# Four linear-attention layers: k scaled ahead of v, tile 0's xhat on ScalarE, the pair swap and q's two products each in one instruction, no kr0 and no qp

### What is the reference?

```python
x = layernorm(x + L1_attn(x))                      # the stage that the change is in, x is 256 x 128 on each core

# L1_attn: H = 128, NH = 16 heads of 8, L = 4 layers
h = conv1d_grouped(gelu(conv1d_grouped(x)))        # two grouped convolutions, 5 taps
h = layernorm(h + x)
for i in range(4):                                 # linear attention
    q = gelu(h @ Wq[i] + bq[i]) + 0.21
    k = gelu(h @ Wk[i] + bk[i]) + 0.21
    v = h @ Wv[i] + bv[i]
    q_r, k_r = rope(q), rope(k)                    # rope(x) = x * cos + pairswap(x) * sin
    z = 1 / (q . mean_over_tokens(k) + 1e-6)       # per head
    kv = k_r^T v / n                               # per head
    h = layernorm(q_r kv * z + h) * g[i] + b[i]
f = gelu(h @ W1 + b1) @ W2 + b2
h = layernorm(f + h)
```

### Which lines change?

k and v are scaled by two instructions, k first, and the order over the tiles is k0 v0 k1 xhat1 v1. VectorE writes only the centred sum of tile 0 (`cen`), and ScalarE multiplies it with `rs` to make xhat of tile 0; the other engines' orders follow. The pair swap of k is one instruction with a reversed pair axis in place of two over the even and the odd columns. The cosine and the sine product of q are one instruction over 256 columns. kc and ks stand in one tile `kcs`, and both tiles of tokens enter kvm by two products each. den is made of one product with a single row (the 1e-6), one with a constant 0.21, and two with q's gelu as it is; the sum with 1e-6 on VectorE goes, and so do the GpSimd and ScalarE instructions that made `kr0` and `qp`. The declarations of the semaphore steps and the layout of the constants follow this and are left out.

```diff
+TO_KV = "k0 v0 k1 apply1 v1"
...
+    def turn_handed(m, act, vec, warm):
+        for t, (got, name) in enumerate(((act, "x0"), (vec, "apply1"))):
+            pe.wait_ge(got.sem, got.after(name))
+            nc.tensor.transpose(turn_bank[t][:, tile(t)], xhat[:, t, :], ident).then_inc(m.sem, 1)
+            if t == 0:
+                stay_warm(warm, 1)
...
         m, act, vec, pool = att_pe[i], att_act[i], att_vec[i], att_pool[i]
-        was_act = att_act[i - 1] if i else conv_act
+        was_act, was_vec = (att_act[i - 1], att_vec[i - 1]) if i else (conv_act, conv_vec)
         pe.wait_ge(q_scaled, i + 1)
         for t in range(T):
+            pe.wait_ge(was_act.sem, was_act.after(f"k{t}"))
+            mm = nc.tensor.matmul(kmean, kg[:, t, :], mean_of[:, 0:1], start=(t == 0), stop=(t == T - 1))
+            if t == T - 1:
+                mm.then_inc(m.sem, 1)
             pe.wait_ge(was_act.sem, was_act.after(f"nF{t}"))
             for n in range(2):
                 mm = nc.tensor.matmul(q_bank[t][:, tile(n)], q_w[:, i, tile(n)], nF[:, tile(t)], start=True, stop=True)
             mm.then_inc(m.sem, 1)
-            pe.wait_ge(was_act.sem, was_act.after(f"k{t}"))
-            mm = nc.tensor.matmul(kmean, kg[:, t, :], mean_of[:, 0:1], start=(t == 0), stop=(t == T - 1))
+        for t in range(T):
+            pe.wait_ge(vec.sem, vec.after(f"kcs{t}", 1))
+            if t == T - 1:
+                pe.wait_ge(was_vec.sem, was_vec.after(f"v{t}"))
+            nc.tensor.matmul(kvm_bank[:, 0:D], kcs[:, t, 0, :], kv_p[:, t, D:2 * D], start=(t == 0), stop=False)
+            mm = nc.tensor.matmul(kvm_bank[:, 0:D], kcs[:, t, 1, :], kv_p[:, t, D:2 * D],
+                                  start=False, stop=(t == T - 1))
         mm.then_inc(m.sem, 1)
-        pe.wait_ge(pool.sem, pool.after("kr0"))
-        nc.tensor.matmul(kvm_bank[:, 0:D], kr0[:], kv_p[:, 0, D:2 * D], start=True, stop=False)
-        pe.wait_ge(vec.sem, vec.after("k1", 2))
-        nc.tensor.matmul(kvm_bank[:, 0:D], kc[:, 1, :], kv_p[:, 1, D:2 * D], start=False, stop=False)
-        nc.tensor.matmul(kvm_bank[:, 0:D], ks[:, 1, :], kv_p[:, 1, D:2 * D], start=False, stop=True).then_inc(m.sem, 1)
+        pe.wait_ge(set_pool.sem, set_pool.after("z_eps"))
         pe.wait_ge(vec.sem, vec.after("kmh"))
-        for t in range(T):
-            if t == 0:
-                pe.wait_ge(pool.sem, pool.after("qp0"))
-            else:
-                pe.wait_ge(act.sem, act.after("qp1"))
-            nc.tensor.matmul(den[:, t * HEADS:(t + 1) * HEADS], qp[:, tile(t)], kmh[:], start=True, stop=True).then_inc(m.sem, 1)
+        nc.tensor.matmul(den, ones[0:1, :], z_eps[:], start=True, stop=False)
+        nc.tensor.matmul(den.rearrange("p (t h) -> p t h", t=T), c21[:], kmh[:].unsqueeze(1).to_broadcast([P, T, HEADS]),
+                         start=False, stop=False)
+        for t in range(T):
+            pe.wait_ge(act.sem, act.after(f"q{t}"))
+            mm = nc.tensor.matmul(den[:, t * HEADS:(t + 1) * HEADS], qg[:, t, 0, :], kmh[:], start=False, stop=(t == T - 1))
+        mm.then_inc(m.sem, 1)
         pe.wait_ge(vec.sem, vec.after("kvm"))
         for t in range(T):
-            if t == 1:
-                pe.wait_ge(vec.sem, vec.after("qs1"))
-            nc.tensor.matmul(o_bank[t][:, 0:D], qc[:, tile(t)], kvm[:], start=True, stop=False)
-            nc.tensor.matmul(o_bank[t][:, 0:D], qs[:, tile(t)], kvm[:], start=False, stop=True).then_inc(m.sem, 1)
+            pe.wait_ge(vec.sem, vec.after(f"qcs{t}"))
+            nc.tensor.matmul(o_bank[t][:, 0:D], qcs[:, t, 0, :], kvm[:], start=True, stop=False)
+            nc.tensor.matmul(o_bank[t][:, 0:D], qcs[:, t, 1, :], kvm[:], start=False, stop=True).then_inc(m.sem, 1)
...
             for t in range(T):
                 nc.tensor.matmul(down_bank[t][:, 0:D], ones[0:1, :], rows[0:1, ROWS["f_b2"]], start=True, stop=False)
-        turn(pe, m, xhat, turn_bank, vec, warm=q_bank[0])
+        if i + 1 < L:
+            turn_handed(m, act, vec, q_bank[0])
+        else:
+            turn(pe, m, xhat, turn_bank, vec, warm=q_bank[0])
     was_act = att_act[L - 1]
...
-    def handed(i, m, pe, vec):
-        if i < L:
+    def handed(i, m, pe, vec, pool):
+        if i == L:
             for t in range(T):
-                act.wait_ge(pe.sem, pe.after("sumT", t))
-                nc.scalar.copy(sumF[:, t, :], sum_turned[t]).then_inc(m.sem, 1)
+                act.wait_ge(pe.sem, pe.after("hT", t))
+                gained(i, t, turn_bank[t]).then_inc(m.sem, 1)
+            return
+        for t in range(T):
+            act.wait_ge(pe.sem, pe.after("sumT", t))
+            nc.scalar.copy(sumF[:, t, :], sum_turned[t]).then_inc(m.sem, 1)
         if 1 <= i < L - 1:
             keep_kv(i + 1)
-        for t in range(T):
+        act.wait_ge(vec.sem, vec.after("cen0"))
+        act.wait_ge(pool.sem, pool.after("rstd", 0))
+        nc.scalar.mul(xhat[:, 0, :], cen[:], rs[:, 0:1]).then_inc(m.sem, 1)
+        for t in range(T):
+            act.wait_ge(vec.sem, vec.after(f"k{t}"))
+            nc.scalar.activation(kg[:, t, :], kv_p[:, t, 0:D], ACT.Gelu).then_inc(m.sem, 1)
             act.wait_ge(pe.sem, pe.after("hT", t))
-            if i < L:
-                nc.scalar.copy(nF[:, tile(t)], turn_bank[t][:, tile(t)]).then_inc(m.sem, 1)
-            else:
-                gained(i, t, turn_bank[t]).then_inc(m.sem, 1)
-            if i < L:
-                act.wait_ge(vec.sem, vec.after(f"kv{t}"))
-                nc.scalar.activation(kg[:, t, :], kv_p[:, t, 0:D], ACT.Gelu).then_inc(m.sem, 1)
+            nc.scalar.copy(nF[:, tile(t)], turn_bank[t][:, tile(t)]).then_inc(m.sem, 1)
     keep_kv(0)
     keep_kv(1)
...
         m, pe = att_act[i], att_pe[i]
         was_act = att_act[i - 1] if i else conv_act
         for t in range(T):
-            act.wait_ge(pe.sem, pe.after("q", t))
-            for n, dst in enumerate((qg, qsg)):
-                nc.scalar.activation(dst[:, tile(t)], q_bank[t][:, tile(n)], ACT.Gelu,
+            act.wait_ge(pe.sem, pe.after(f"q{t}"))
+            for n in range(2):
+                nc.scalar.activation(qg[:, t, n, :], q_bank[t][:, tile(n)], ACT.Gelu,
                                      bias=q_bias[:, n * L + i:n * L + i + 1]).then_inc(m.sem, 1)
-                if (t, n) == (1, 0):
-                    act.wait_ge(m.sem, m.after("q1"))
-                    nc.scalar.activation(qp[:, tile(1)], qg[:, tile(1)], ACT.Identity, bias=offset[:, 0:1]).then_inc(m.sem, 1)
         for t in range(T):
             act.wait_ge(was_act.sem, was_act.after(f"nF{t}"))
             gained(i, t, nF).then_inc(m.sem, 1)
         split_tern(i + 1)
...
-    def kv_scaled_by(i, m, pe):
-        def kv(t):
+    def to_kv(i, m, pe, pool, parts, order):
+        def part(n, t):
+            dve.wait_ge(pool.sem, pool.after("rstd", t))
             dve.wait_ge(pe.sem, pe.after("kv", t))
-            nc.vector.scalar_tensor_tensor(out=kv_p[:, t, :], in0=kv_bank[t][:, 0:2 * D], scalar=rs[:, t:t + 1],
-                                           in1=kv_w[:, i, 2 * D:4 * D], op0=ALU.mult, op1=ALU.add).then_inc(m.sem, 1)
-        return kv if i < L else None
+            at = slice(n * D, (n + 1) * D)
+            nc.vector.scalar_tensor_tensor(out=kv_p[:, t, at], in0=kv_bank[t][:, at], scalar=rs[:, t:t + 1],
+                                           in1=kv_w[:, i, (2 + n) * D:(3 + n) * D], op0=ALU.mult, op1=ALU.add).then_inc(m.sem, 1)
+        def centre(t):
+            dve.wait_ge(m.sem, m.after(f"aggr{t}"))
+            nc.vector.tensor_scalar(cen[:], sums[t], mv[:, t, 0:1], None, ALU.subtract).then_inc(m.sem, 1)
+        steps = {**parts, **norm_parts(dve, m, sums, 1e-12, lambda t: dve.wait_ge(m.sem, m.after(f"sum{t}"))), "cen": centre,
+                 "k": lambda t: part(0, t), "v": lambda t: part(1, t),
+                 "apply": lambda t: norm_apply(dve, m, sums, xhat, pool, t)}
+        for n in f"{order} {TO_KV}".split():
+            steps[n[:-1]](int(n[-1]))
...
+        def in_pairs(v):
+            return v.rearrange("p (a b) -> p a b", b=2)
         def turned_k(t):
             dve.wait_ge(was_act.sem, was_act.after(f"k{t}"))
-            for odd in range(2):
-                nc.vector.scalar_tensor_tensor(out=ks[:, t, odd::2], in0=kg[:, t, 1 - odd::2], scalar=0.21, in1=sin_t[:, t, odd::2],
-                                               op0=ALU.add, op1=ALU.mult).then_inc(m.sem, 1)
-            nc.vector.scalar_tensor_tensor(out=kc[:, t, :], in0=kg[:, t, :], scalar=0.21, in1=cos_t[:, t, :],
+            nc.vector.scalar_tensor_tensor(out=kcs[:, t, 0, :], in0=kg[:, t, :], scalar=0.21, in1=turn_t[:, t, 0, :],
                                            op0=ALU.add, op1=ALU.mult).then_inc(m.sem, 1)
-        def turned_q(t, part):
-            dst, src, at, by = ((qc, qg, "q", "cosF"), (qs, qsg, "qsw", "sinF"))[part]
-            dve.wait_ge(act.sem, act.after(f"{at}{t}"))
```

(75 more changed lines are left out.)

### What did one profiled run look like?

The page is one execution under the profiler, slowest core; times in us unless marked ns, Lnnn a source line. Parts: engine busy times, 40 slices in busy tenths (PEclk is TensorE's granted clock), DMA queues, the critical chain, the costliest instruction groups (busy, mean ns, idle before and its releaser), DMA issues.

```text
span 137.8 us, 2539 instructions; the slowest of 8 cores (133.6 to 137.8 us)
## 1 busy us (share of the span) xinstructions
PE 122.0 (89%) x868; PEld 112.2 (81%) x868; DVE 96.6 (70%) x314; ACT 75.5 (55%) x189; POOL 46.8 (34%) x69
## 2 busy tenths in 40 slices
PE   7872799999949999998976999999999998899990
PEld 7861699879939999997974898787979796899980
DVE  0263337744897999976897747989999887798023
ACT  4415547184525749768781283777766570585130
POOL 5308803981395420023752411505050315000012
PEclk9998569999999999999997557999999999999999
DMA  4999991717599995000000000000000000000001
GB/s 125 175 328 333 344 292 44 200 45 210 107 328 270 332 307 194 0 0 2 0 2 0 5 0 0 2 0 0 5 2 0 0 5 0 0 0 0 5 0 38
DMA packets 2319, 12.75 MB, mean 93 GB/s; under 512 B 257, under 2 KB 513, under 8 KB 2050
## 3 DMA queue, kind: packets, MB, share of 16 engines
q1 hardware_dynamic: 2306, 12.59, 30.4%
HBM read 12.46 MB, written 0.13 MB: 91 GB/s over the span
## 4 chain that ended last, share of the span: by engine, by line
PE 60%; DVE 17%; DMA 6%; POOL 5%; issue 4%; ACT 4%; SPq 1%; POOLq 0%; DVEq 0%
PE bank L381 10%; PE bank L478 9%; PE bank L382 8%; PE bank L386 8%; DMA expert<-in_expert 6%; PE bank L625 4%; POOL rs L369 4%; PE bank L375 3%; PE bank L650 2%; DVE st L338 2%; DVE c1F L1123 2%; DVE hg L997 2%; DVE xhat L353 2%; PE bank L569 1%; PE bank L678 1%
## 5 line engine op out<-in xcount | busy, mean ns | idle before, releaser
L369 POOL TENSOR_TENSOR rs<-ve,minus_half 128x1 f32<-128x1 f32 x20 | 11.2, 561 | 55.9 <-DVE ve L346 55.7
L805 ACT ACTIVATE g<-bank,router 128x256 f32<-128x256 f32 x32 | 15.0, 473 | 15.3 <-PE bank L386 15.2
L1093 DVE SCALAR_TENSOR_TENSOR p<-bank,router,g 128x256 f32<-128x256 f32 x32 | 15.3, 480 | 11.2 <-ACT g L805 8.3
L1311 POOL TENSOR_TENSOR w1lo<-expert,w1hi 128x512 fp32r<-128x512 f32 x16 | 20.3, 1289 | 7.5 <-ACT w1hi L753 7.5
L381 PE MATMUL bank<-x1hi,w1hi 128*128 128x256 f32 x64 | 21.5, 336 | 0.4 <-ACT x1hi L761 0.4
L478 PE MATMUL bank<-expert,p 128*128 128x128 f32 x128 | 19.3, 274 | 0.0
L382 PE MATMUL bank<-x1hi,w1lo 128*128 128x256 f32 x64 | 18.6, 290 | 0.0
L386 PE MATMUL bank<-x1lo,w1hi 128*128 128x256 f32 x64 | 18.5, 289 | 0.0
L478 PEld LDWEIGHTS bank<-expert,p 128*128 128x128 f32 x128 | 16.8, 190 | 0.1
L391 PE MATMUL bank<-mean_of 128*128 128x128 f32 x90 | 14.4, 303 | 1.0 <-POOL euler L1294 1.0
L391 PEld LDWEIGHTS bank<-mean_of 128*128 128x128 f32 x90 | 13.3, 221 | 1.2 <-POOL euler L1294 1.0
(11 more groups left out here) (211 smaller groups left out, 304.8 us busy)
## 6 DMA issues: line engine op xcount, KB each, us to landing
expert<-in_expert SPq DMA_DIRECT2D x8, 768.0 KB, 9.0
tern<-in_tern SPq DMA_DIRECT2D x1, 2816.0 KB, 18.9
att_w<-in_att_w SPq DMA_DIRECT2D x1, 1536.0 KB, 11.4
late<-in_late SPq DMA_DIRECT2D x1, 887.5 KB, 16.0
router<-in_router SPq DMA_DIRECT2D x1, 264.0 KB, 5.3
first<-in_first SPq DMA_DIRECT2D x1, 256.0 KB, 2.9
second<-in_second SPq DMA_DIRECT2D x1, 256.0 KB, 3.1
out<-acc SPq DMA_DIRECT2D x2, 64.0 KB, 1.5
```

What stands on the lines that cost most here:

```text
L369: nc.gpsimd.tensor_tensor(rs[:, t:t + 1], ve[:, t:t + 1], minus_half[:, 0:1], ALU.pow).then_inc(steps.sem, 1)
L805: nc.scalar.activation(g[:, s % 2, :], gate_bank[s % 2][:, 0:N], ACT.Gelu_apprx_tanh, bias=router[:, at:at + 1]).then_inc(moe_gelu, 1)
L1093: nc.vector.scalar_tensor_tensor(out=p[:, e % 2, j, :], in0=up_bank[s % 2][:, 0:N], scalar=router[:, at:at + 1], in1=g[:, s % 2, :], op0=A ...
L1311: nc.gpsimd.tensor_tensor(w1lo[:, e % W1SETS, half], expert[:, e % SLOTS, EXPERT["w1"]][:, half], w1hi[:, e % W1SETS, half].bitcast(F32), ...
```

### How fast was the old version?

| what | value |
|---|---|
| time, median of 3 runs | 141.47 us (140.94 to 141.50) |
| the profiled execution | 139.61 us |
| its span on the slowest core, 0 | 137.8 us (cores: 133.6 to 137.8) |
| busy TensorE | 122.0 us, 89% |
| busy VectorE | 96.6 us, 70% |
| busy ScalarE | 75.5 us, 55% |
| busy GpSimd | 46.8 us, 34% |
| chain that ended last | TensorE 60%, VectorE 17%, DMA 6%, GpSimd 5% of the span |
| mean granted TensorE clock of core 0 | 0.938 of full |

### Faster or slower?

Run time went up by 3.6%.

The changed kernel takes 145.63 us, median of 4 runs (144.43 to 147.76), against 141.30 us for the kernel before (140.94 to 141.50); the ratio is 1.0365 with a 95% interval of 1.0286 to 1.0444. In some executions of every kernel the cores of one half of the chip show a lower granted clock and take some per cent longer: the ratio is taken without them and the medians with them, and the two medians give 1.031. The kernel is slower, as forecast, but by about twice the forecast's 2.1 us. The profiled execution of the change took 145.75 us, near its median; that of before took 139.61 us, 1.7 us under its own, so the two profiles stand further apart than the two kernels do.

A forecast was written before the change was run, and what follows sets the result against it. TensorE was taken to bound the four attention layers. Three layers at 0.6 us gave 1.8 us, layer 0 another 0.7 us, less 0.4 us for rough front estimates: about +2.1 us, so 143.6 us, range 141.4 to 145.0.

The forecast's parts named there:

- TensorE bounds the layers, and the change adds to it: Four attention layers: TensorE ends last, its pieces form an almost unbroken chain, and the change adds TensorE work.
- kvm ends about level, 0.05 us later: kvm: one more product, 0.22 us, against a removed wait of the kc product, 0.18 us late; ends 0.05 us later.
- The denominators put 0.4 us per layer on the path: Denominators: four products hold TensorE's weight path about 1.0 us, the old two 0.53; some 0.4 us lands on the path.
- The front costs 0.1 to 0.25 us, 0.15 taken: Layer front: tile 1's xhat stands behind cen, k0, v0 and k1, 0.1 to 0.25 us later; 0.15 entered the sum.
- Per layer 0.6 us: Each layer at full clock: 0.05 + 0.4 + 0.15 = 0.6 us, three layers 1.8 us.
- 0.4 us taken off the sum: Whole sum: 0.4 us deducted because the estimates for the front are rough.
- Layer 0 runs at half the clock, and the change costs 0.7 us more there: Layer 0, granted clock 0.54: three added products would cost 1.3 us, but the clock returns during the layer, so 0.7 us.
- The rest of the kernel stays as it was: Stages outside the attention layers: the prediction's sum has no term for them.

### Why the direction was right and the size was not

The kernel became slower, as forecast, because the change adds TensorE work on the path that bounds the four attention layers, and that is the main cause of the measured loss. But the forecast of 2.1 us was half of the 4.33 us measured: two terms of its sum were sized too low, 0.4 us was taken off without a row, and the stages outside the layers did not stay as they were. At the full clock the stretch from the convolutions to the small network grew from 31.63 to 34.54 us, by 2.91 us of the 4.33 us between the medians. Of that, 2.16 us are the denominators (with two products of q in place of the four the stretch was 32.38 us), and 0.70 us the new front of the layer, in which k is scaled ahead of v and tile 0's xhat goes through cen and ScalarE (with the old front it was 33.84 us); together 2.86 us.

- *TensorE bounds the layers, and the change adds to it.* Right. The chain of the changed kernel runs through TensorE from the turn of tile 1's xhat to o without a gap. Of the steps that went from the other engines, those of the denominators had ended in time before; those of k had cost TensorE 0.33 us of waiting inside kvm in a layer.
- *kvm ends about level, 0.05 us later.* Right within 0.1 us: from the end of xhat to the end of kvm it was 2.63 us before and 2.61 after. Three products with two waits took 0.99 us of the chain, four without a wait 0.89 us; the forecast had seen one of the two waits, and q and the mean of k ahead of them took 0.08 us more.
- *The denominators put 0.4 us per layer on the path.* This is the term that was mis-sized. It measured 0.55 us (a layer of 7.84 us with the four products against 7.29 us with the old two). The estimate gave all four products the pace of the old two. But one has a single row of weights between products of 128 rows, and TensorE starts its weight load 0.42 us after the last one instead of 0.21, and the next 0.34 us later. With the same sum over 128 rows a layer was 7.54 us, 0.30 us less for the same number of products. So four products of 128 rows cost 0.25 us more than two, less than the forecast, and the single row put 0.30 us on top. The Trainium skill, TensorEngine Tiling (Array Packing), Key Properties, says that a change of the tiling mode drains TensorE. The gaps on both sides of the one-row load, and their going with 128 rows, would agree with that; whether the one-row product is such a change no run here shows.
- *The front costs 0.1 to 0.25 us, 0.15 taken.* It measured 0.26 us per layer, just above its upper end (a layer of 7.58 us with the old front). The centred sum (cen) stands between the statistics of the two tiles, and k0, v0, k1 stand ahead of tile 1's xhat, which TensorE turns before q; how the 0.26 us divide between them is not shown. ScalarE's xhat of tile 0 gains nothing, because in TensorE's order the turn of tile 1's comes ahead of q.
- *Per layer 0.6 us, and 0.4 us taken off the sum.* A layer cost 0.80 us (7.84 against 7.04). The deduction for rough estimates had no row behind it and went the wrong way; with 0.55 for the denominators, 0.26 for the front and nothing off, four layers are 3.2 us at most, and 2.9 us were measured.
- *Layer 0 runs at half the clock, and the change costs 0.7 us more there.* Not borne out. Before, seven of the eight cores had part of the stretch from the convolutions to the small network at 0.50, and it took 31.63 to 35.01 us, 33.07 in the mean of the eight; in the profiled execution of the change four cores had the full clock all through it, and it took 34.53 to 38.23 us, 35.39 in the mean. At the clocks that were granted the layers so grew by 2.3 us, less than the 2.91 at the full clock: part of the time at 0.50 had moved ahead of them.
- *The rest of the kernel stays as it was.* That was the silent assumption, and it failed by more than any term. Between the medians about 1.4 us (4.33 less 2.91) lie outside the layers at the full clock. In the two profiled executions, which stand further apart (139.61 and 145.75 us), it was more: from the router weights (wts) to the end of the convolutions the eight cores took 33.0 us before and 34.1 to 38.3 after, 3.0 us more in the mean. In the expert stage the 128x16 product of VectorE that makes these weights fell behind a GpSimd subtraction on seven of eight cores and took 1.25 instead of 0.17 us, so on core 1 TensorE stood still for 3.2 instead of 1.9 us. On six of the eight cores, five of them among those seven, the granted clock then fell to 0.50 for 3.4 us or longer at 40 to 43 us; before, on none. Over all profiled kernels the late product alone cost 1.1 us of this stretch, a fall of the clock alone 1.6 us, and both together 2.7 to 5.3 us. The Trainium skill, SBUF — State Buffer, in the section on its two separate sides, says that a VectorE operation with two SBUF inputs and a GpSimd operation that reads SBUF share a port pair, and that whichever starts first holds it for the whole instruction. The product has two SBUF inputs and agrees: 0.17 us when it started 0.14 us ahead, and 1.25 us, to the end of GpSimd's 1.26 us, when it started 0.04 us behind.

What makes the product late is shown in part: with the two new constants behind all other tiles, one core of eight had it, with all the rest of the change in place. What a fall of the clock follows is not settled: it came on 15 of 24 cores with the late product and on 6 of 40 without. That the late product makes up the 1.4 us of the medians is not shown either. With GpSimd held back until the weights were made, no core of the profiled execution had it, and that execution took 142.43 us, with 33.1 us for the stretch on the five cores without a fall; but the three others took 145.13 to 146.22 us. With the constants moved the kernel took 145.18 us as well, and on six of the eight cores the clock fell between the end of the convolutions and layer 0, for up to 13.7 us. Beside the late product, low-clock stretches are the only thing found that tells the long cores from the short ones, but why the changed kernel has more or longer ones is open. Putting kr0 and qp back together was not tried.

### What carries over to other kernels?

An operation that an engine with room does in time costs nothing, and folding it into the engine that bounds the stage does, however small it looks: two products of a few columns cost 0.93 us over four layers here, and a single row in one of them 1.23 us more. Do constants and biases with the row count of the neighbouring products, or on another engine. Give the operand that the bounding engine needs first the first place in the feeding engine's order. And look in the trace at the stages that a change does not touch: two new constants in memory changed the order of two instructions in the expert stage on seven of eight cores, and placed behind all other tiles they did so on one, though the time, 145.18 us, was not measurably shorter for it.

### What did the runs show of the hardware?

- A product with one row of weights between products with 128 rows cost 0.30 us more per layer than the same product with 128 rows, at a granted clock of 1.00.
- The place of a tile in a partition's memory changed the time of a small VectorE operation beside a GpSimd one: 128x2 elements took 0.16 or 0.33 us, the longer time on 3 of 24 cores with the old places and on 27 of 40 with places 636 bytes further on.
- A two-input product of 128x16 on VectorE took 1.25 us when it started 0.04 us behind a GpSimd subtraction of 1.26 us, and 0.17 us when it started ahead of one.
- A stretch of 3.4 us at a granted clock of 0.50 in the expert stage cost a core about 1.6 us by the end of the convolutions (34.6 against 33.0 to 33.2 us), where the late product alone cost 1.1.
- A reversed pair axis as input is no dearer than a plain one. Timeline of the changed kernel, core 2, the plain product (L1203) and the one with the pairs swapped (L1205):

```profile
91.53 0.28 DVE L1203 SCALAR_TENSOR_TENSOR kcs<-kg,late 128x128 f32<-128x128 f32 x1
...
91.73 0.28 DVE L1205 SCALAR_TENSOR_TENSOR kcs<-kg,late 128x128 f32<-128x128 f32 x1
```
